# Experts split into two halves of the batches (64 virtual experts), and four batches of the feed-forward stage taken singly

**Profile.** How to read it: one execution, slowest core, us unless ns; L and a number is a source line. 1 busy time by engine, 2 the same in 40 slices (tenths; PEclk the granted TensorE clock), 3 DMA queues, 4 the chain that set the end, 5 groups by cost and what they waited for, 6 DMA issues and landing times.

```text
span 797.4 us, 15761 instructions
## 1 busy us (share of the span) xinstructions
PE 500.9 (63%) x4460; PEld 398.6 (50%) x4461; DVE 432.9 (54%) x1404; ACT 326.2 (41%) x732; POOL 387.6 (49%) x620
## 2 busy tenths in 40 slices
PE   2479989999887775454453211177557665666647
PEld 0246666666655664444453100176556565656526
DVE  5868898888874747364363533033433334443317
ACT  0268888888884353233133200053324333332100
POOL 5556666666530446463563573015554445545520
PEclk9779999999999989688687555589897798978659
DMA  7990000001405001110110112433323233222168
GB/s 221 303 259 16 1 0 0 0 0 53 162 2 159 31 34 46 41 49 30 41 46 26 49 56 75 125 100 84 91 74 88 65 90 92 85 82 69 37 231 313
DMA packets 68853, 66.31 MB, mean 83 GB/s; under 512 B 8912, under 2 KB 60336, under 8 KB 68800
## 3 DMA queue, kind: packets, MB, share of 16 engines
q1 hardware_dynamic: 52096, 43.64, 19.0%
q0 software_dynamic: 8192, 17.84, 6.3%
q10 hardware_dynamic: 8512, 4.20, 1.9%
HBM read 40.86 MB, written 27.93 MB: 86 GB/s over the span
## 4 chain that ended last, share of the span: by engine, by line
issue 41%; PE 27%; DVE 10%; another core or an unknown queue 9%; ACT 4%; SPq 3%; DMA 2%; POOL 1%; DVEq 1%; POOLq 0%; ACTq 0%
PE PS L1231 7%; DVE L L1379 5%; PE PS L991 5%; PE PS L1014 3%; PE PS L966 3%; PE PS L1249 2%; PE PS L1300 2%; SPq L425 2%; PE PS L994 1%; PE PS L1223 1%; PE PS L1030 1%; PE PS L1240 1%; PE PS L1019 1%; ACT V L886 1%
## 5 line engine op out<-in xcount | busy, mean ns | idle before, releaser
L677 POOL DMA_INDIRECT ys<-YQ,yidx x128 | 122.5, 957 | 153.5 <-DVE yidx L1759 120.1
L659 POOL DMA_INDIRECT xs<-YQ,posi x128 | 123.7, 966 | 127.6 <-issue 64.0
L1379 DVE TENSOR_TENSOR L<-PS,BIAS 128x768 f32<-128x768 f32 x128 | 116.6, 952 | 24.6 <-PE PS L994 22.3
L1231 PE MATMUL PS<-BIAS,V 128*128 x320 | 78.9, 403 | 74.8 <-ACT YT L881 46.5
L1757 DVE SCALAR_TENSOR_TENSOR YQ<-PS,tag,YQ 128x128 f32 x160 | 56.1, 351 | 127.1 <-remote 53.5
L725 ACT ACTIVATE PR<-L 128x768 f32<-128x768 f32 x128 | 105.9, 842 | 44.7 <-DVE L L1379 39.1
L1231 PEld LDWEIGHTS PS<-BIAS,V 128*128 128x128 f32 x320 | 65.3, 233 | 81.4 <-issue 81.4
L1111 PE MATMUL PS<-w2s,hid 128*128 128x128 f32 x256 | 48.3, 366 | 67.3 <-ACT hid L795 38.8
L1111 PEld LDWEIGHTS PS<-w2s,hid 128*128 128x128 f32 x256 | 44.6, 271 | 72.0 <-ACT hid L795 41.9
L873 ACT ACTIVATE L<-PS 128x384 f32<-128x384 f32 x40 | 19.6, 490 | 124.7 <-remote 63.1
L991 PE MATMUL PS<-YQ 32*128 32x256 f32 x512 | 47.3, 439 | 16.1 <-DVE L L1379 14.9
(11 more groups left out here) (275 smaller groups left out, 1118.6 us busy)
## 6 DMA issues: line engine op xcount, KB each, us to landing
PR<-xs SPq DMA_DIRECT2D x160, 72.0 KB
BIAS<-ys SPq DMA_DIRECT2D x12, 512.0 KB, 7.4
modb<-mod_rows SPq DMA_DIRECT2D x1, 4096.0 KB, 14.1
dist_rep<-dist_row SPq DMA_DIRECT2D x4, 768.0 KB, 7.5
xs<-pad_row SPq DMA_DIRECT2D x33, 72.0 KB, 14.3
xs<-pad_row SPq DMA_DIRECT2D x1, 2304.0 KB, 18.2
X<-in_x ACTq DMA_DIRECT2D x4, 512.0 KB, 7.1
BIAS<-dist_rep SPq DMA_DIRECT2D x4, 512.0 KB, 8.9
```

The costliest lines, as they stand in the source:

```text
L659: pool.indirect_dma_start(out=xs, out_offset=bass.IndirectOffsetOnAxis(ap=posi[j][:, t * TOPK + k:t * TOPK + k + 1], axis=0), in_=ROWS[j][ ...
L677: pool.indirect_dma_start(out=ys, out_offset=bass.IndirectOffsetOnAxis(ap=yidx[:, n:n + 1], axis=0), in_=YQ[:, n * D:(n + 1) * D], in_offs ...
L1231: last = pe.matmul(bank(2 + 2 * par + j // 2, 2 * INNER, (j % 2) * 2 * INNER), xgT[par][:, j * P:(j + 1) * P], w13[:, bass.ds(e * (2 * INN ...
L1379: return dve.tensor_tensor(L[u % 2][:, :].rearrange("p (j w) -> p j w", j=2), PS[:, at:at + 2, 0:HW], BIAS[:, u, :].rearrange("p (j w) -> ...
```

**Starting point.**

| | value |
|---|---|
| median of 3 runs | 799.19 us (797.88 to 811.37) |
| profiled execution, its own time | 799.23 us |
| profiled execution, span | 797.4 us |
| PE busy | 500.9 us (63%) |
| DVE busy | 432.9 us (54%) |
| POOL busy | 387.6 us (49%) |
| ACT busy | 326.2 us (41%) |
| scatters to `xs` (L659) | 128, 966 ns each, 123.7 us |
| scatters to `ys` (L677) | 128, 957 ns each, 122.5 us |

**Computes.**

```python
h = _layernorm(x) * (1 + ca) + sa
x = x + ga * attn_ref(h)            # attention, then relu(z @ W1) @ W2 with 512 hidden features
h = _layernorm(x) * (1 + cb) + sb
x = x + gb * ffn_ref(h)
# ffn_ref:
scores = sigmoid(h @ gate_w.T)                       # 32 experts
_, topk_ids = top_k(scores + e_bias, 4)
topk_w = scores of topk_ids, divided by their sum
g, u = h @ w1[e], h @ w3[e]                          # 128 -> 96, per expert
out = sum over the 4 experts of (silu(g) * u * topk_w) @ w2[e]
```

**Change tried.** Batches 0 to 7 and batches 8 to 15 count and place their rows apart: expert e of the second half is virtual expert 32 + e, with a region of its own in `xs`. The table has 128 + 64 = 192 tiles. The 64 blocks of zero rows are written by SyncE (16 before the first tile, 24 between the first tile loads) and ScalarE (24). The first tiles wait only for the scatters of the first half, and the first gathers of the end only for the first half of the scatters to `ys`. In the feed-forward stage four batches instead of two go singly ahead of the turns. The diff, cut to its core (left out: the table tiles on VectorE, which grow from 32 to 64 columns):

```diff
@@ -43,9 +43,12 @@
 QH = 4
 DW = 144
 YROWS = NT * P * TOPK
-REGION = NB * SEQ + P
-DUMMY = NE * REGION
-XTILES = NT * TOPK + NE
+HALVES = 2
+HB_ = NB // HALVES
+NV = HALVES * NE
+REGION = HB_ * SEQ + P
+DUMMY = NV * REGION
+XTILES = NT * TOPK + NV
 XG = 4
 SLOTS = 64
 LIVES = YROWS // (SLOTS * P)
...
+        def z_bank(b):
+
+            return 3 if b == 0 or b % 2 == 1 else 7
+
         def all_turns(eng, turn, entered=False):
 
             def pair(k):
@@ -276,7 +285,7 @@
 
             def one(k):
                 turn(pair(k), pair(k - 1), pair(k - 2) if k > 2 else [], pair(k + 1), k, (k - 1) // 2)
-            for k in range(3 if entered else 2, NPAIR + 2):
+            for k in range(4 if entered else 3, NPAIR + 2):
                 one(k)
 
...
@@ -420,9 +429,12 @@
 
             sp.wait_ge(s["zero_done"], 32)
             sp.wait_ge(s["pad_ready"], 1)
-            for g in range(NE // 8):
-                for row in load_many(mybir.EngineType.SP, pads, g * 8, DUMMY):
+            def zero_behind(first):
+
+                for row in load_many(mybir.EngineType.SP, pads, first, DUMMY):
                     sp.dma_start(xs[bass.ds(row, P), :], pad_row[:, :]).then_inc(s["pad_done"], 16)
+            for first in range(0, SP_PADS, 8):
+                zero_behind(first)
 
             sp.wait_ge(s["t_ready"], 1)
 
@@ -439,23 +451,33 @@
                                  xs[bass.ds(rows[j], P), :]).then_inc(s[f"x_rows{buf + j // XG}"], 16)
             first, second = rows_at(0), rows_at(2)
             for i in range(GROUP):
-                sp.wait_ge(s[f"scat{i}"], 16 * NT * TOPK // GROUP)
-            sp.wait_ge(s["pad_done"], 16 * NE)
+                sp.wait_ge(s[f"scat{i}"], 16 * TPB * TOPK * HB_ // GROUP)
+            sp.wait_ge(s["pad_done"], 16 * (SP_PADS + ACT_PADS))
             load_pair(first, 0)
             load_pair(second, 2)
-            with sp.Fori(0, XSTEPS // 4 - 1) as four:
-                i = four * 4
+
+            def load_four(i):
+
                 for pair in range(2):
                     rows = rows_at(i + 2 * pair + 4)
                     sp.wait_ge(s["xt_ev"], i + 2 * pair + 2 + 2)
                     load_pair(rows, 2 * pair)
-
-            for g in range(SLOTS // 16):
-                sp.wait_ge(s[f"yst{g}"], 16 * 16 * LIVES)
+            for i in range(3):
+                zero_behind(SP_PADS + ACT_PADS + 8 * i)
+                load_four(4 * i)
+            for i in range(GROUP):
+                sp.wait_ge(s[f"scat{i}"], 16 * NT * TOPK // GROUP)
+            sp.wait_ge(s["pad_done"], 16 * NV)
+            with sp.Fori(3, XSTEPS // 4 - 1) as four:
+                load_four(four * 4)
+
             sp.wait_ge(s["y_ev"], XG * (XSTEPS + 2))
             ysv = ys[0:YROWS, :].rearrange("(b p t k) d -> b p (t k d)", b=NB, t=TPB, p=P)
             for b in range(NB):
                 r = b % len(G)
+                if b % HB_ == 0:
+                    for g in range(SLOTS // 16):
+                        sp.wait_ge(s[f"yst{g}"], 16 * 16 * (b // HB_ + 1))
                 if b >= len(G):
                     sp.wait_ge(s[f"g_free{r}"], 1)
                 sp.dma_start(G[r].rearrange("p t k d -> p (t k d)"), ysv[b]).then_inc(s[f"g_rows{r}"], 16)
...
+            def single(b, n):
+                normal(b, n, b)
+                routed(b, n, 0)
+                copies(b, n)
             m_evac(0, 0)
             context(NB - 1, 1)
             relu(0, 0)
+            m_evac(1, 1)
             yn_T(NB - 1)
-            m_evac(1, 1)
-            normal(0, 0, 0)
             relu(1, 1)
-            routed(0, 0, 0)
-            copies(0, 0)
             m_evac(2, 2)
+            single(0, 0)
             relu(2, 2)
             m_evac(3, 3)
-            normal(1, 1, 1)
-            routed(1, 1, 0)
             relu(3, 3)
-            copies(1, 1)
+            single(1, 1)
+            for i in range(2):
+                y_squares(4 + i, dust[i])
+            m_evac(4, 0)
+            relu(4, 0)
+            single(2, 2)
+            m_evac(5, 1)
+            relu(5, 1)
+            single(3, 3)
             all_turns(act, turn)
 
...
+            act.wait_ge(s["zero_done"], 32)
+            act.wait_ge(s["pad_ready"], 1)
+            for first in range(SP_PADS, SP_PADS + ACT_PADS, 8):
+                for row in load_many(mybir.EngineType.Activation, pads, first, DUMMY):
+                    act.dma_start(xs[bass.ds(row, P), :], pad_row[:, :]).then_inc(s["pad_done"], 16)
...
             def mlp_out(b, n):
                 pe.wait_ge(s["relu_act"], b + 1)
-                if at(b, 1):
+                if at(b, 2):
                     pe.wait_ge(s["y_ready"], NB)
                 elif not at(b, 0):
-                    pe.wait_ge(s["z_done"], b)
+                    pe.wait_ge(s["z_done"], max(b, 2))
                 for t in range(TPB):
                     for ch in range(HID // P):
-                        last = pe.matmul(bank(3 + 4 * (n % 2), P, t * P), hid[n % 2][:, ch, t * P:(t + 1) * P], w2s[:, ch, :],
+                        last = pe.matmul(bank(z_bank(b), P, t * P), hid[n % 2][:, ch, t * P:(t + 1) * P], w2s[:, ch, :],
                                          start=(ch == 0), stop=(ch == HID // P - 1))
                 last.then_inc(s["m_z"], 1)
 
@@ -1143,36 +1179,40 @@
                                      skip_group_check=True)
                 return last
 
-            def all_before(n):
-
-                count(0, rest, OH[n % 2][:, 0, :, :])
-                return count(0, onesb, OH[n % 2][:, 1, :, :])
+            def all_before(n, half):
+
+                count(2 * half, rest, OH[n % 2][:, 0, :, :])
+                return count(2 * half, onesb, OH[n % 2][:, 1, :, :])
 
             def ranks(b, n):
 
+                half = b // HB_
                 pe.wait_ge(s["r_mask"], b + 1)
-                if not at(b, 0):
-                    all_before(n + 1)
-                    count(1, rest, OH[(n + 1) % 2][:, 1, :, :])
-                count(0, tri, OH[n % 2][:, 0, :, :], start=at(b, 0))
-                count(1, onesb, OH[n % 2][:, 0, :, :])
-                count(1, tri, OH[n % 2][:, 1, :, :]).then_inc(s["r_rank"], 1)
+                if b > 0:
+                    all_before(n + 1, (b - 1) // HB_)
+                if b % HB_ > 0:
+                    count(2 * half + 1, rest, OH[(n + 1) % 2][:, 1, :, :])
+                count(2 * half, tri, OH[n % 2][:, 0, :, :], start=at(b, 0))
+                count(2 * half + 1, onesb, OH[n % 2][:, 0, :, :])
+                count(2 * half + 1, tri, OH[n % 2][:, 1, :, :]).then_inc(s["r_rank"], 1)
 
             def turn(products, rows, places, nxt, k, used):
                 if products:
                     m_transposes(*products[0])
-                if places:
+                if k > 3:
                     ranks(*places[0])
                 if products:
                     hidden(*products[0])
                     m_transposes(*products[1])
                     mlp_out(*products[0])
+                if k == 3:
+                    ranks(*places[1])
                 if products:
                     hidden(*products[1])
                     mlp_out(*products[1])
                 for i, (b, n) in enumerate(rows):
                     row_transposes(b, n, b - 1, ROW_BANKS[i])
-                if places:
+                if k > 3:
                     ranks(*places[1])
                 for i, batch in enumerate(rows):
                     scores(*batch, ROW_BANKS[i])
@@ -1183,27 +1223,37 @@
             pe.wait_ge(s["w1_scaled"], 1)
             hidden(0, 0)
             ctx_T(NB - 1)
+            m_transposes(1, 1)
             mlp_out(0, 0)
             yn_T(NB - 1)
+            hidden(1, 1)
             y_out(NB - 1)
-            m_transposes(1, 1)
-            hidden(1, 1)
+            m_transposes(2, 2)
+            mlp_out(1, 1)
             logits(0, 0)
-            mlp_out(1, 1)
+            hidden(2, 2)
             ranks(0, 0)
-            m_transposes(2, 2)
-            hidden(2, 2)
+            m_transposes(3, 3)
             mlp_out(2, 2)
-            m_transposes(3, 3)
             hidden(3, 3)
             logits(1, 1)
             mlp_out(3, 3)
             ranks(1, 1)
+            m_transposes(4, 0)
+            hidden(4, 0)
+            logits(2, 2)
+            mlp_out(4, 0)
+            m_transposes(5, 1)
+            hidden(5, 1)
+            ranks(2, 2)
+            mlp_out(5, 1)
+            logits(3, 3)
             all_turns(pe, turn)
 
             pe.wait_ge(s["pos_ready"], NB)
-            all_before(NB - 1).then_inc(s["cnt_pe"], 1)
+            all_before(NB - 1, HALVES - 1).then_inc(s["cnt_pe"], 1)
             pe.wait_ge(s["tv_ready"], 1)
+            pe.wait_ge(s["h2_copies"], NB)
             for j in range(4):
                 last = pe.matmul(PS[0:1, 1, j * P:(j + 1) * P], tv[:, j:j + 1], ident[:, :], start=True, stop=True)
             last.then_inc(s["tv_pe"], 1)
...
```

(72 more changed lines are left out.)

**Estimate beforehand.** Where the change acts, the prediction took the kernel as bound by latency, not by one busy engine. Its sum was 799 + 46 - 5 - 5 - 6 + 1 = 830 us, with a range of 811 to 843.

**Effect.** The kernel now needs 1.9% more time.

The changed kernel takes 818.43 us (median of 10 runs, 813.38 to 828.76), the kernel before in the same comparison 804.45 us (10 runs, 797.88 to 811.73). The ratio of the two, taken from the fast runs of each, is 1.0186, with a 95% interval of 1.0143 to 1.023: slower by about 15 us, and on neither side of 2% for certain. The profiled execution took 814.47 us, with a span of 812.4 us against 797.4.

A forecast was written before the change was run, and what follows sets the result against it.

The forecast's parts named there:

- The main cause: Expert stage: 64 virtual experts make 192 tiles and 48 steps; the added eight lie wholly on the path, +46 us.
- the likeliest class: Whole kernel: slower by over 2%, chance 0.76, against 0.20 for within 2% and 0.04 for faster by over 2%.
- the price of a step: Expert stage: each step lasts 5.80 us whatever the tiles hold, so eight more steps add 46 us.
- The feed-forward stage: Feed-forward stage: two more batches singly replace a pair's turn, estimated 22 us against 28, giving back 6 us.
- the end: End of the kernel: the first gather need not wait for the last scatter's landing, giving back 5 us.
- The start: Before the first tile load: pad writes split between SyncE's and ScalarE's queues, giving back 5 us.
- the wider tables: Tables of 64 columns: they add about 1 us.
- the longer list of zero rows: Before the first tile load: ScalarE's 24 pad writes at 0.66 us each take 15.8 us, instead of 21.02 us before.
- The strongest case against the forecast: Feed-forward stage: idle 10.84 us before the count copy and a like gap go, giving another 18 us; 812 us, within 2%.

**Why the prediction was right in direction and forecast twice the loss.**

**The main cause was named rightly: 64 virtual experts make 192 tiles of 160, and the eight added steps of the expert stage lie wholly on the path.** With the scatters of the results to memory taken out, the two kernels show the bare price: their 40 and 48 steps span 133.3 and 162.7 us, so eight steps cost 29.4 us, and nothing that the change gives back is as large. With all work in them the changed kernel takes 1.0186 of the time before (1.0143 to 1.023), 15 us more. The kernel before with nothing changed but the eight added steps takes 1.0441 (1.0316 to 1.0566), 35 us more. The forecast was 830 us, 31 us more, with a chance of 0.76 on a loss of over 2%; the loss measured lies at that border, so the range was met and the likeliest class is neither met nor missed.

**The step of the prediction that failed in size is the price of a step.** It divided the stage by its steps, 226.1 / 39 = 5.80 us, "whatever the tiles hold", and multiplied by eight: +46 us. The stage grew by 26.0 us. A step is 3.4 us of work, and the other 2.4 us were not the step's. They came from GpSimd's 128 scatters to `ys`, of which there are as many after as before: without them the 40 steps of the kernel before fall from 226.1 to 133.3 us, TensorE is busy 97% of that, and the granted clock is 0.99 instead of 0.85. The trace of before had the hint in it: TensorE was idle 74.8 us of the stage, not in equal parts in every step but for the most part beside scatters. About 59 us of it lie beside the nine places where GpSimd issued eight in a row, six times 5.2 to 7.7 us in one piece. A cost that comes in lumps belongs to what makes the lumps.

**The sum is off by 16 us and not by the 20 us of this term because others were off as well.** The feed-forward stage came out 9 us worse than forecast and the end 5 us better. That part of the agreement is luck.

**The scatters also cost the changed kernel less, 90 us up to the first sum instead of 104, which the prediction had no term for.** Most of that difference is the end, which is told below: 10.0 of the 13.4 us lie behind the last product. Between the products it is 89.4 us instead of 92.8, hardly more than the 3 us by which two profiles of the same work differ. Against the kernel before with eight more steps, which is the fairer match, the difference is clearer: up to the first sum its scatters cost 106.8 us (284.7 less the 177.9 of 48 steps without scatters), and none of that is a wait at the end.

**Scatters cost more in bursts, but are dear without them too.** Around eight in a row the longest stop of ScalarE, VectorE or TensorE is 3 to 10 us each time. Behind the five longest stops of TensorE in the changed kernel (4.8 to 8.6 us) the granted clock is 0.50 to 0.71 for the next 5 us, against 1.00 in the 5 us before them, and the next step takes 4.8 to 5.6 us instead of 3.4. The kernel before has nine such bursts, the changed one seven. A pause on GpSimd after each four scatters in the changed kernel (3.2 us without a scatter) left none and took the 48 steps from 252.1 to 230.4 us and the whole from 1.0186 to 0.9983 of the time before (0.9948 to 1.0018). That the grouping matters is thereby shown. It is the smaller part of the price: with no burst left, the scatters still cost 82.7 us of the whole span, instead of 89.5. The pauses also made GpSimd late. It held up the end by 16.0 us and the stage once by 10, so what the grouping alone is worth may be more than these runs show.

That the change has fewer bursts because its scatters are spread over more steps is only argued, from rows: four scatters take 4 x 1.26 = 5.05 us to issue and are due every 40 / 32 = 1.25 steps before, which is 4.2 us at 3.36 us a step, and every 1.5 steps after, 5.0 us. Before, GpSimd can't keep up when the steps run fast, and groups queue; afterwards it just can. The kernel before with eight dummy steps behind it, where the scatters are as dense as before, had eleven bursts, which fits.

**The start gave back 3.4 us where 5 less 1 for the wider tables was forecast: right, by another sum.** The forecast had the longer list of zero rows down from 21.0 to 15.8 us. It took 20.21 us: ScalarE's 24 writes took 0.84 us each, where 0.66 had been taken from SyncE's queue working alone. That the two queues slow each other down is the likely reason, but GpSimd still issued scatters to `xs` during the first 4.5 us of them, and no run separates the two. The gain came mostly from an earlier start: the writes begin 11.1 us behind the last position instead of 13.8. The first tile load started at 509.62 us instead of 510.76, with the last position 2.3 us later than before.

**The end gave back 9.8 us where 5 was forecast.** The 5 us of the wait for the last scatter's landing are right: the first sum starts 0.9 us after the last scatter is issued, and 6.1 us after it with the full wait put back. (The forecast took the scatter issued at 761.92 us for the last; the last one is issued at 763.19.) The other part, 4.7 us, is that the last scatters came sooner behind the last products: 15.1 us instead of 19.8. That was not in the forecast, and it differs from run to run; with the full wait put back it is 18.9 us.

**The feed-forward stage gave nothing; the forecast said 6 us.** It lasted 211.2 us before and 214.2 us after. The estimate of 22 us for two single batches against 28 us for a pair had no row behind its first number: in the trace of before the first two positions are 13.9 us apart, 27.8 us for two, as long as a pair. The loss lies in the opening: from the first position to the sixth it is 77.1 us before and 80.8 after, from there to the last 134.1 and 133.4. Whether the singles give back a few microseconds that the halves cost is open; with the old order the stage took 218.5 us in the one profile there is, and the times of that kernel (805.6 to 831.3 us) are too far apart to say.

**The strongest case against the forecast did not come true as told.** It put the time at 812 us and needed the idle time ahead of the count copy to go. It stayed, 9.46 us against 10.84. The measured time is nearer to that case than to the forecast by luck: it came about through the expert stage instead.

What stays open is how the scatters hold up the other engines. In the changed kernel GpSimd issues eight from 531.66 us to 541.5, and ScalarE stands idle from 533.3 to 543.1 us though its work is there; one packet of an instruction queue lies near the beginning of that stop, at about 534.5 us. The Trainium skill, "Runtime: NRT & Kernel Launch", section "Instruction fetch mechanics", says that each engine fetches its instructions by a DMA queue of its own, in blocks of 16 KiB, and that this is mostly hidden. Without the scatters this case's trace agrees in the main: 11 such packets in 40 steps (those of one queue hold 16 KiB, those of the other 8) and no idle time of TensorE, ScalarE or VectorE over 2.9 us. Whether it is this fetch that waits behind GpSimd's scatters was not tried; that packet itself took 1.5 us, and several stops have no such packet near them in the trace. Nor was it tried whether the stops belong to the issuing of the scatters or to the data that they move, since both went when the scatters were left out.

**What to carry to other kernels.**

Before a stage's time is divided by its steps, split it into the bottleneck engine's busy time and its idle time, and ask which event each lump of idle time stands beside; only what the added step really repeats scales with it. A scatter from GpSimd that looks free, since GpSimd is half idle, can still hold up the other engines, most of all when many are issued in a row: take them out once, to see what they cost, and try them with a short pause between small groups. Then look at the end as well, since a pause also makes the last scatter late. And padding that grows with the number of parts (32 more tiles for 32 more part ends) is a price in full steps, to be set against what an earlier start can give.

**What was not expected of the hardware.**

- 128 indirect scatters of 128 rows, 0.96 us each on GpSimd, cost 103.6 us, 0.81 us each, in a stage whose engines had no long wait for their landing before its end; 10.8 us of that lie at the end, and 23.7 us are TensorE being busy longer at a lower granted clock (0.82 instead of 0.97).
- Making GpSimd busier by pauses between its scatters (144.62 us in the stage instead of 112.96) made the kernel 2% faster.
- Two queues that each write 72 KB blocks to memory took 0.84 and 0.89 us a block side by side, where one alone took 0.66; the 40 blocks took some 20 us, 0.51 us a block, so the second queue brought little.
- One and the same kernel varies by some per cent: runs of the kernel before lay between 793.55 and 817.49 us. The cause is open.
